# Decoder layer on eight cores: the first two projection blocks' codes come as int32 over SyncE's queue and are centred by VectorE

## The chip, the cores and the metric

The kernel runs on the 8 cores of one Trainium2 chip. Each core works on its own 4 of the 32 sequences with a full copy of the weights; the cores never talk to each other. The time is device microseconds (us) of the slowest core, and runs are told by their median.

## The reference

One decoder layer on `x` (32 sequences of 64 tokens, 512 wide): grouped-query attention with 32 query heads and 8 key/value heads of 128, then a cross attention on a context, then a gated feed-forward layer, each followed by a residual and a layer norm. The attention weights are integer codes 0 to 15 with one scale for each 128 input rows:

```python
def _dequant(codes, scales):
    w = codes.astype(jnp.float32) - 8.0
    return w * jnp.repeat(scales, GS, axis=0)      # GS = 128
q = hidden_states @ _dequant(q_codes, q_scales)    # k and v alike
q, k = _rope(q), _rope(k)
attn = softmax(einsum('bhqd,bhkd->bhqk', q, k) * HD ** -0.5 + causal)
out = einsum('bhqk,bhkd->bhqd', attn, v)
x = _layernorm(x + out @ _dequant(o_codes, o_scales))
x = _layernorm(x + xattn(ctx, x, ctx))
x = _layernorm(x + ffn(x))                         # ternary weights
```

## The kernel before

**Work and tiles.** A core has 256 tokens (`TOK`). The attention runs over 8 groups `g`, one for each key/value head; a group has 6 blocks of 128 weight columns (`BLOCKS`: query heads 0 to 3, key 4, value 5). A block's codes lie in `w[:, g]` as 4 chunks (`KC`) of 128x128, so a block is 512 columns (`BLOCK_W`) of `w`, and a group is 3072. The activations are kept as a high and a low f16 part, `xh` and `xl`, made from `x32` in two halves (`X_HALVES`, 2 chunks of 4 each): ScalarE casts a half to `xh` (line 488), VectorE subtracts it from `x32` for `xl` (line 628).

**A block.** TensorE multiplies the codes (less 8, exact in f16) with `xh` and `xl`, in two units of two chunks each (lines 861 and 862, "project"; unit 2b uses the first half of x, unit 2b+1 the second). The scales come afterwards: ScalarE scales the first chunk's sum ("scale", line 505), VectorE adds the other three ("sum", line 661: c = 1, 2, 3). Only three PSUM banks (`ring`) hold units, so a unit waits until the sums of the unit three before it are read (`free_bank`).

**Codes.** They arrive by GpSimd's queue (`load_qkv`, line 394), which turns int32 into f16 on the way. Groups 0 and 1 come in three pieces of two blocks each (1024 columns, semaphores `w_in0_0` to `w_in1_2`), later groups in one. VectorE then subtracts 8 piece by piece (`center`, line 622), which raises `centered`; TensorE waits for `centered` ahead of each unit.

**Queues.** SyncE's queue (line 364) sends the two halves of x, later `s_parts` (the output scales, split in two f16 parts by ScalarE and GpSimd, lines 491 to 494 and 412, written to DRAM) and from it `s_rows` (line 373), which VectorE reads at "scale_low" (line 669). ScalarE's queue sends the output scales `s32` (shown as s), the projection scales `sc_qkv`, the rotary `table`, `ident` and `mask32` (lines 482 to 485). GpSimd's queue sends all codes.

**Order.** Each engine takes its instructions in the order that the table `AT` gives (times of a plan, for sorting alone); every engine is in order, so a wait stops all behind it. ScalarE makes `identb`, `ident_unit` and `mask` (step "mask", lines 508 to 511) between the scales of the third and the fourth block. All three constants share one semaphore, `const_in`, which is waited for at 48, that is for all three. Ahead of the first unit TensorE runs 11 matmuls on zeros (`hold_clock`, line 845).

Of the kernel before, what the change touches and what calls it, by code (L numbers as in the profile page):

```python
# [28 lines left out]

F32 = mybir.dt.float32  # L30
F16 = mybir.dt.float16
BF16 = mybir.dt.bfloat16
ALU = mybir.AluOpType
# [16 lines left out]
BLOCK_W = KC * HD  # L50
QKV_W = BLOCKS * BLOCK_W
OUT_W = REP * HID
PIECE = 2
PIECES = BLOCKS // PIECE
# [6 lines left out]
X_HALVES = (slice(0, KC // 2), slice(KC // 2, KC))  # L61
# [111 lines left out]
def decoder_layer(nc, w_qkv, w_out, s_qkv, s_out, s_parts, x_t, ctx_nat, ctx_tr, w_ffn, a_gate, a_up, a_down,  # L173
                  table_d, mask_d, ident_d, out_d):
    with ExitStack() as ctx:
        def sb(name, shape, dt):
            return ctx.enter_context(nc.sbuf_tensor(name, shape, dt))
# [71 lines left out]
        un = pt[:].rearrange("p a t c -> p a (t c)").rearrange("p a (n c) -> p a n c", n=KC)  # L249
        r2 = sb("r2", [P, TILES, HID], F32)  # L250
        x1h, x1l = (a[:].rearrange("p k c -> p (k c)").rearrange("p (t f) -> p t f", t=TILES) for a in (xh, xl))

# [24 lines left out]
        residual_added = sem("residual_added")  # L277
        const_in, scale_in, s32_in = sem("const_in"), sem("scale_in"), sem("s32_in")
        ctx_in, ctx_turned_in, small_in = sem("ctx_in"), sem("ctx_turned_in"), sem("small_in")
        consts, xh_ready, xl_ready, centered = sem("consts"), sem("xh_ready"), sem("xl_ready"), sem("centered")  # L280
# [71 lines left out]
        def rotate(engine, out, par, pair, m):  # L352
# [4 lines left out]
                table[:, 2 + m, :].unsqueeze(1).unsqueeze(1).to_broadcast([P, 2, SEQS, SEQ]), ALU.mult)  # L357

        block = ctx.enter_context(nc.Block())

        @block.sync
        def _(sp):
            for arrived, ks in zip(x_in, X_HALVES):
                sp.dma_start(x32[:, ks, :], x_t[:, ks, :]).then_inc(arrived, 16)
            sp.wait_ge(s_split, 2)
# [23 lines left out]
        def _(pool):  # L389
            def load_qkv(g):  # L390
                width = QKV_W // len(w_in[g])
                for i, arrived in enumerate(w_in[g]):
                    cols = slice(i * width, (i + 1) * width)
                    pool.dma_start(w[:, g, cols], w_qkv[g, :, cols]).then_inc(arrived, 16)
# [18 lines left out]
            for what, g, i in order("load", "cross_q", "finish_q", "normalise", "context_low", "context_turned_low"):  # L413
# [6 lines left out]
                elif what == "cross_q":  # L420
                    pool.wait_ge(block_sum, BLOCKS * g + QUERY[2 * i + 1] + 1)
                    if g == 0:
                        pool.wait_ge(const_in, 48)
                    if g >= 1:
# [56 lines left out]
        def _(act):  # L481
            act.dma_start(s32[:], s_out).then_inc(s32_in, 16)
            act.dma_start(sc_qkv[:], s_qkv).then_inc(scale_in, 16)
            for dst, src in ((table, table_d), (ident, ident_d), (mask32, mask_d)):
                act.dma_start(dst[:], src).then_inc(const_in, 16)
            for arrived, ks in zip(x_in, X_HALVES):
                act.wait_ge(arrived, 16)
                nc.scalar.activation(xh[:, ks, :], x32[:, ks, :], ACT.Copy).then_inc(xh_ready, 1)

            act.wait_ge(s32_in, 16)  # L490
            nc.scalar.activation(s_top[:], s32[:], ACT.Copy, scale=S_UNIT).then_inc(s_top_ready, 1)
            nc.scalar.activation(s_unit[:], s32[:], ACT.Copy, scale=S_UNIT).then_inc(s_top_ready, 1)
            act.wait_ge(s_top_ready, 1)
            nc.scalar.activation(s16[:, 0, :], s_top[:], ACT.Copy).then_inc(s_split, 1)
            act.wait_ge(scale_in, 16)
            for what, g, i in order("scale", "center_out", "mask", "exp", "swap_q", "swap_k", "copy_v", "copy_p", "split_high", "context",
# [10 lines left out]
                elif what == "mask":  # L507
                    act.wait_ge(const_in, 48)
                    nc.scalar.activation(identb[:], ident[:], ACT.Copy)
# [108 lines left out]
        def _(dve):  # L618
            def center(g, i):
                dve.wait_ge(w_in[g][i % len(w_in[g])], 16)  # L620
                cols = slice(i * PIECE * BLOCK_W, (i + 1) * PIECE * BLOCK_W)
                nc.vector.tensor_scalar(w[:, g, cols], w[:, g, cols], -8.0, None,
                                        ALU.add).then_inc(centered, 1)

            nc.vector.memset(idle, 0.0).then_inc(idle_ready, 1)
            for n, ks in enumerate(X_HALVES):
                dve.wait_ge(xh_ready, n + 1)
                nc.vector.tensor_tensor(xl[:, ks, :], x32[:, ks, :], xh[:, ks, :], ALU.subtract).then_inc(xl_ready, 1)
            dve.wait_ge(scale_in, 16)
            for what, g, i in order("center", "sum", "scale_low", "scale_high", "cross_k", "cos_k", "cos_q",  # L630
                                    "finish_k", "top", "inverse", "split_low"):
                par = g % 2
                if what == "center":
                    center(g, i)
                elif what == "sum":
# [38 lines left out]
                elif what in ("cross_k", "cos_k"):  # L674
                    dve.wait_ge(block_sum, BLOCKS * g + K + 1)
                    if g == 0:
                        dve.wait_ge(const_in, 48)
                    m, out, done = (1, k_js[:], k_crossed) if what == "cross_k" else (0, k_rot[:, par], k_rotated)
# [7 lines left out]
                elif what == "cos_q":  # L686
                    dve.wait_ge(block_sum, BLOCKS * g + QUERY[2 * i + 1] + 1)
                    if g == 0:
                        dve.wait_ge(const_in, 48)
                    if g >= 2:  # L690
# [144 lines left out]
        def _(pe):  # L835
# [14 lines left out]
            for what, g, i in order("project", "scores", "turn_v", "turn_p", "values", "output", "residual_0", "residual_1"):  # L850
                par = g % 2
                if what == "project":
                    block_i, half = i // 2, i % 2
                    pe.wait_ge(centered, PIECES * g + block_i // PIECE + 1)
                    unit_n = 2 * BLOCKS * g + i
# [45 lines left out]
                elif what == "turn_v":  # L901
                    pe.wait_ge(block_sum, BLOCKS * g + V + 1)
                    pe.wait_ge(exp_ready, 2 * g + 2)
                    if g == 0:
                        pe.wait_ge(const_in, 48)
                    for t in range(TILES):
# [233 lines left out]
```

## Time and profile before

| | |
|---|---|
| median of 3 runs | 214.49 us (214.45 to 215.43) |
| the profiled execution | 215.74 us |
| its span (core 7, the slowest) | 213.9 us |
| spans of the eight cores | 209.1 to 213.9 us |
| TensorE / VectorE / ScalarE / GpSimd busy | 86% / 78% / 65% / 41% of the span |

The profiled execution's time holds 1.84 us that lie outside core 7's span. Lines of the profile are those of the kernel before. "Landing" is the time from an instruction that issues a transfer to the arrival of its last part. In the timeline a line gives start, duration, engine, source line, operation, what is written from what is read, and in brackets how long the engine stood idle before it and what ended that.

### The profile page before, as it was taken

To read this page: it belongs to the slowest core of one execution; us is meant where nothing else is said; L and a number is where in the kernel's file an instruction comes from. 1 tells how busy PE (TensorE), PEld (TensorE's weight loads), DVE (VectorE), ACT (ScalarE), POOL (GpSimd) and SP (SyncE) were. 2 spreads that over 40 slices of the span, in tenths; PEclk is the share of its full clock that TensorE was granted. 3 is DMA by queue.
4 is the path that set the end of the run, shared out by engine and by line. 5 is a ranking of instruction groups with operands and counts; after the bars stand their busy time and mean duration, and the time that the engine had idled before them with its cause. 6 is when DMAs were issued, how large, how long until landed. Compare 5 with 4: busy or idle time off the path is not lost.

```text
span 213.9 us, 4581 instructions; the slowest of 8 cores (209.1 to 213.9 us)
## 1 busy us (share of the span) xinstructions
PE 184.8 (86%) x1544; PEld 126.2 (59%) x1544; DVE 167.8 (78%) x368; ACT 139.6 (65%) x369; POOL 87.2 (41%) x99
## 2 busy tenths in 40 slices
PE   7187776879999999999999979999699888999970
PEld 2055564656856766767667546444377776787840
DVE  0369989999999999999999985426898986443384
ACT  3426669789699598697795995741699974433420
POOL 8306264272473462552634543127478731000002
PEclk9979999999999999999999996799999999999997
DMA  5999999999799999999992710004999950000002
GB/s 121 164 176 165 170 162 234 151 233 184 137 136 179 182 183 159 190 253 170 209 171 61 139 62 0 0 3 64 148 152 152 193 111 0 3 0 3 0 3 98
DMA packets 7942, 26.32 MB, mean 123 GB/s; under 512 B 1168, under 2 KB 1616, under 8 KB 7920
## 3 DMA queue, kind: packets, MB, share of 16 engines
q0 software_dynamic: 3744, 14.81, 42.9%
q1 hardware_dynamic: 3552, 10.83, 23.1%
q10 hardware_dynamic: 624, 0.39, 0.9%
q8 instruction: 13, 0.21, 0.4%
q14 instruction: 9, 0.07, 0.1%
HBM read 40.25 MB, written 0.59 MB: 191 GB/s over the span
## 4 chain that ended last, share of the span: by engine, by line
PE 71%; DVE 9%; ACT 7%; issue 6%; DMA 4%; POOL 1%; POOLq 0%; DVEq 0%; ACTq 0%
PE ring L861 10%; PE ring L862 9%; PE ps_s L897 7%; PE acc L882 6%; PE acc L883 6%; PE acc L884 6%; DMA w<-in_w_qkv 4%; PE ps_o L926 3%; PE acc L1021 2%; PE acc L994 2%; ACT prob L524 2%; PE ring L972 2%; PE acc L1022 2%; PE ring L1013 2%; PE ring L1012 2%
## 5 line engine op out<-in xcount | busy, mean ns | idle before, releaser
L861 PE MATMUL ring<-xh,w 128*128 128x256 f16 x192 | 46.0, 277 | 13.8 <-issue 8.5
L661 DVE SCALAR_TENSOR_TENSOR part<-ring,sc_qkv,part 128x256 f32<-128x256 f32 x96 | 45.1, 476 | 3.1 <-ACT part L505 2.3
L862 PE MATMUL ring<-xl,w 128*128 128x256 f16 x192 | 46.0, 277 | 0.0
L505 ACT ACTIVATE part<-ring,sc_qkv 128x256 f32<-128x256 f32 x48 | 23.2, 484 | 25.8 <-PE ring L862 25.6
L430 POOL TENSOR_TENSOR q_rot<-q_rot,q_sw 128x512 f32<-128x512 f32 x16 | 20.9, 1306 | 39.2 <-ACT q_sw L533 29.8
L861 PEld LDWEIGHTS ring<-xh,w 128*128 128x128 f16 x192 | 19.4, 101 | 27.6 <-issue 18.8
L354 POOL TENSOR_TENSOR q_js<-q_all,table 128x512 f32<-128x512 f32 x16 | 20.3, 1270 | 24.2 <-DVE q_all L661 23.5
L882 PE MATMUL acc<-wo,oh 128*128 128x512 f16 x64 | 25.3, 395 | 0.1
L883 PE MATMUL acc<-wo_low,oh 128*128 128x512 f16 x64 | 25.3, 395 | 0.0
L884 PE MATMUL acc<-wo,ol 128*128 128x512 f16 x64 | 25.2, 394 | 0.0
L524 ACT ACTIVATE prob<-ps_s,top 128x64 f32<-128x64 f32 x64 | 19.4, 331 | 2.7 <-DVE top L701 2.6
L533 ACT ACTIVATE q_sw<-q_js 64x512 f32<-64x512 f32 x32 | 20.2, 630 | 0.9
L862 PEld LDWEIGHTS ring<-xl,w 128*128 128x128 f16 x192 | 19.0, 99 | 2.5
L452 POOL TENSOR_TENSOR rstd<-meanvar,minus_half 128x1 f32<-128x1 f32 x6 | 3.9, 644 | 38.0 <-DVE meanvar L723 38.0
L606 ACT ACTIVATE pn<-ring,ag 128x128 f32<-128x128 f32 (+1 forms) x20 | 7.6, 379 | 16.0 <-PE ring L1013 16.0
L897 PEld LDWEIGHTS ps_s<-k_rot,q_rot 128*128 128x128 f32 x128 | 16.4, 200 | 0.3
L897 PE MATMUL ps_s<-k_rot,q_rot 128*128 128x64 f32 x128 | 16.0, 281 | 0.0
L545 ACT ACTIVATE wo<-wo 128x2048 f16<-128x2048 f16 x8 | 15.6, 1952 | 0.0
L661 DVE SCALAR_TENSOR_TENSOR q_all<-ring,sc_qkv,part 128x256 f32<-128x256 f32 x32 | 15.2, 475 | 0.1
L524 ACT ACTIVATION_READ_ACCUMULATOR prob<-ps_s,top 128x1 f32 x64 | 14.3, 224 | 0.0
L1013 PE MATMUL ring<-xl,w 128*128 128x128 f16 (+1 forms) x80 | 11.8, 224 | 0.0
L1012 PE MATMUL ring<-xh,w 128*128 128x128 f16 (+1 forms) x80 | 11.8, 224 | 0.0
(143 smaller groups left out, 461.4 us busy)
## 6 DMA issues: line engine op xcount, KB each, us to landing
s_rows<-s_parts SPq DMA_DIRECT2D x8, 1024.0 KB, 18.6
w<-in_w_qkv POOLq DMA_DIRECT2D x6, 768.0 KB, 16.1
wo<-in_w_out POOLq DMA_DIRECT2D x8, 512.0 KB, 18.5
w<-in_w_ffn POOLq DMA_DIRECT2D x5, 768.0 KB, 18.3
w<-in_w_qkv POOLq DMA_DIRECT2D x6, 256.0 KB, 12.0
x<-in_x_t SPq DMA_DIRECT2D x2, 256.0 KB, 4.8
x<-in_ctx_nat SPq DMA_DIRECT2D x1, 512.0 KB, 19.5
ct<-in_ctx_tr SPq DMA_DIRECT2D x1, 512.0 KB, 23.3
```

The costliest lines, as they stand in the source:

```text
L354: return engine.tensor_tensor(out.rearrange("p s h q -> p h s q"), q_all[:, par, 2 * pair:2 * pair + 2, :].rearrange("p h (s q) -> p h s q ...
L430: nc.gpsimd.tensor_tensor(q_rot[:, par, i], q_rot[:, par, i], q_sw[:, i], ALU.add).then_inc(q_final, 1)
L505: nc.scalar.activation(part[:, n % 3, 0, :], ring[2 * n % RING][:, 0:TOK], ACT.Copy, scale=sc_qkv[:, g, i, 0:1]).then_inc(act_scaled, 1)
L524: ins = nc.scalar.activation(prob[:, par, n, :], ps_s[:, n * SEQ:(n + 1) * SEQ], ACT.Exp, bias=top[:, par, n:n + 1], accum_out=total[:, pa ...
L533: nc.scalar.activation(q_sw[upper:upper + HALF, i], q_js[lower:lower + HALF, i], ACT.Copy).then_inc(q_swapped[i], 1)
L661: nc.vector.scalar_tensor_tensor(out, ring[(2 * n + c // 2) % RING][:, c % 2 * TOK:(c % 2 + 1) * TOK], sc_qkv[:, g, block_i, c:c + 1], par ...
L861: nc.tensor.matmul(out, lhs, by_sequence(xh[:, c, :]), start=True, stop=False)
L862: m = nc.tensor.matmul(out, lhs, by_sequence(xl[:, c, :]), start=False, stop=True)
L882: nc.tensor.matmul(acc[j][:], oh[:, par, j, h, :], high, start=False, stop=False)
L883: nc.tensor.matmul(acc[j][:], oh[:, par, j, h, :], low, start=False, stop=False)
L884: ins = nc.tensor.matmul(acc[j][:], ol[:, par, j, h, :], high, start=False, stop=end)
L897: ins = nc.tensor.matmul(ps_s[:, n * SEQ:(n + 1) * SEQ], q_rot[:, par, pair, s].rearrange("p h q -> p (h q)"), k_rot[:, par, s * SEQ:(s + ...
```

## The change

The first two blocks of group 0 no longer come over GpSimd's queue. SyncE's queue sends, in this order: first half of x, block 0's codes as int32, second half of x, block 1's codes as int32, `ident`, `mask32`. The int32 codes land in the tile `r2`, which nothing else uses until the end of the cross attention. VectorE turns each block into f16 and subtracts 8 in one instruction, between the two `xl` steps and behind them. Block 0 has its own semaphore, `first_centered`; block 1 raises `centered`. `table` keeps ScalarE's queue and has its own semaphore. ScalarE's `s_top` moves between its two casts of x.

```diff
+        codes = r2[:].rearrange("p t f -> p (t f)").bitcast(I32)
...
-            for arrived, ks in zip(x_in, X_HALVES):
-                sp.dma_start(x32[:, ks, :], x_t[:, ks, :]).then_inc(arrived, 16)
+            for i, ks in enumerate(X_HALVES):
+                sp.dma_start(x32[:, ks, :], x_t[:, ks, :]).then_inc(x_in[i], 16)
+                sp.dma_start(codes[:, block_cols(i)], w_qkv[0, :, block_cols(i)]).then_inc(codes_in[i], 16)
+            for dst, src in ((ident, ident_d), (mask32, mask_d)):
+                sp.dma_start(dst[:], src).then_inc(const_in, 16)
...
                 for i, arrived in enumerate(w_in[g]):
+                    if g == 0 and i == 0:
+                        continue
...
-            for dst, src in ((table, table_d), (ident, ident_d), (mask32, mask_d)):
-                act.dma_start(dst[:], src).then_inc(const_in, 16)
-            for arrived, ks in zip(x_in, X_HALVES):
-                act.wait_ge(arrived, 16)
+            act.dma_start(table[:], table_d).then_inc(table_in, 16)
+            x_high(0)
             act.wait_ge(s32_in, 16)
             nc.scalar.activation(s_top[:], s32[:], ACT.Copy, scale=S_UNIT).then_inc(s_top_ready, 1)
+            x_high(1)
...
                 nc.vector.tensor_tensor(xl[:, ks, :], x32[:, ks, :], xh[:, ks, :], ALU.subtract).then_inc(xl_ready, 1)
+                dve.wait_ge(codes_in[n], 16)
+                nc.vector.tensor_scalar(w[:, 0, block_cols(n)], codes[:, block_cols(n)], -8.0, None,
+                                        ALU.add).then_inc((first_centered, centered)[n], 1)
...
                 if what == "center":
-                    center(g, i)
+                    if g or i:
+                        center(g, i)
...
-                    pe.wait_ge(centered, PIECES * g + block_i // PIECE + 1)
+                    if g == 0 and block_i == 0:
+                        pe.wait_ge(first_centered, 1)
+                    else:
+                        pe.wait_ge(centered, PIECES * g + block_i // PIECE + 1)
```

The waits for `const_in` become `table_in` 16 where the table is read, and `const_in` 32 where `ident` and `mask32` are.

VectorE, its first instructions, before (`w_in0_0` is the piece with blocks 0 and 1, `w_in0_1` that with blocks 2 and 3):

```order
L625 MEMSET idle 128x256
L628 TENSOR_TENSOR xl<-x,xh 128x512 [waits xh_ready] x2
L622 TENSOR_SCALAR w<-w 128x1024 [waits w_in0_0,scale_in]
L661 SCALAR_TENSOR_TENSOR part<-ring,sc_qkv,part 128x256 [waits act_scaled]
L622 TENSOR_SCALAR w<-w 128x1024 [waits w_in0_1]
L661 SCALAR_TENSOR_TENSOR part<-ring,sc_qkv,part 128x256 [waits sums,first_sum]
```

VectorE, the same place with the change (`codes_in0` and `codes_in1` are the int32 codes of block 0 and block 1; `r` is the tile `r2`):

```order
L639 MEMSET idle 128x256
L642 TENSOR_TENSOR xl<-x,xh 128x512 [waits xh_ready]
L644 TENSOR_SCALAR w<-r 128x512 [waits codes_in0]
L642 TENSOR_TENSOR xl<-x,xh 128x512 [waits xh_ready]
L644 TENSOR_SCALAR w<-r 128x512 [waits codes_in1]
L679 SCALAR_TENSOR_TENSOR part<-ring,sc_qkv,part 128x256 [waits act_scaled,scale_in]
L636 TENSOR_SCALAR w<-w 128x1024 [waits w_in0_1]
L679 SCALAR_TENSOR_TENSOR part<-ring,sc_qkv,part 128x256 [waits sums,first_sum]
```

The first sum (of block 0) stands behind both centerings, so it now waits for block 1's codes.

SyncE's queue, before, up to the first `s_rows`:

```order
L364 DMA x<-in_x_t 128x512 x2
L366 DMA s_parts<-s 32x2x512 [waits s_split]
L373 DMA s_rows<-s_parts 128x2x2048 [waits s_sent]
```

SyncE's queue, the same place with the change:

```order
L370 DMA x<-in_x_t 128x512
L371 DMA r<-in_w_qkv 128x512
L370 DMA x<-in_x_t 128x512
L371 DMA r<-in_w_qkv 128x512
L373 DMA ident<-in_ident_d 128x128
L373 DMA mask<-in_mask_d 128x64
L375 DMA s_parts<-s 32x2x512 [waits s_split]
L382 DMA s_rows<-s_parts 128x2x2048 [waits s_sent]
```

The second half of x moves from the second to the third place, and `ident`, `mask32` and `s_parts` stand behind both blocks of codes.

## Rows read from the trace of the kernel before

**Rows 1.** Spans and granted TensorE clock of two cores.
```profile
core 2: 210.0 us, clock 0.988
core 7: 213.9 us, clock 0.971
```

**Rows 2.** Core 7's chain, its start: start, length, piece.
```profile
1.25 8.60 DMA w<-in_w_qkv
9.95 0.62 DVE w L622
10.62 0.40 PE ring L861
```

**Rows 3.** The "scores" step's first matmul (line 893), eight times, on core 2, then on core 7.
```profile
L893 PE MATMUL ps_s<-mask,identb x8: 376/379/379, 25.9 to 126.8; 128*128 128x512 bf16 x8
...
L893 PE MATMUL ps_s<-mask,identb x8: 376/379/379, 27.6 to 128.6; 128*128 128x512 bf16 x8
```

**Rows 4.** Busy time by stretch, core 7: PE, PEld, DVE, ACT, POOL, clock, DMA share, GB/s.
```profile
10.60:13.50 2.90, 2.88 (x14) 2.08 (x15) 1.21 (x3) 0.58 (x2) 0.00 (x0) 0.50 1.03 160
13.50:24.00 10.50, 7.26 (x56) 4.84 (x54) 9.79 (x24) 5.92 (x13) 3.77 (x3) 1.00 1.05 172
```

**Rows 5.** DMA issues of core 7: count, KB of one, us to landing.
```profile
x<-in_x_t SPq DMA_DIRECT2D x1, 256.0 KB, 3.3
x<-in_x_t SPq DMA_DIRECT2D x1, 256.0 KB, 6.2
sc_qkv<-in_s_qkv ACTq DMA_DIRECT2D x1, 96.0 KB, 6.4
table<-in_table_d ACTq DMA_DIRECT2D x1, 128.0 KB, 8.2
ident<-in_ident_d ACTq DMA_DIRECT2D x1, 64.0 KB, 9.5
mask<-in_mask_d ACTq DMA_DIRECT2D x1, 32.0 KB, 11.7
s_parts<-s SPq DMA_DIRECT2D x1, 64.0 KB, 6.7
```

**Rows 6.** When these and the first `s_rows` were issued, core 7, timeline.
```profile
0.74 0.85 SPq L364 DMA_DIRECT2D x<-in_x_t  x2
1.18 0.44 ACTq L483 DMA_DIRECT2D sc_qkv<-in_s_qkv  x1
2.61 0.54 ACTq L485 DMA_DIRECT2D mask<-in_mask_d  x1
10.30 0.33 SPq L366 DMA_DIRECT2D s_parts<-s  x1
17.00 1.16 SPq L373 DMA_DIRECT2D s_rows<-s_parts  x2
```

**Rows 7.** Queues of core 7 from 1 to 4 us: packets, MB, share of 16 engines.
```profile
q1 hardware_dynamic: 238, 0.44, 48.8%
q10 hardware_dynamic: 99, 0.10, 18.3%
```

**Rows 8.** The same from 7.5 to 14 us.
```profile
q0 software_dynamic: 498, 0.91, 91.0%
q10 hardware_dynamic: 353, 0.15, 13.0%
```

**Rows 9.** Timeline of core 7: VectorE and ScalarE around the first blocks.
```profile
9.95 0.61 DVE L622 TENSOR_SCALAR w<-w 128x1024 f16<-128x1024 f16 x1 [1.22 <-DMA w<-in_w_qkv]
12.27 0.48 DVE L661 SCALAR_TENSOR_TENSOR part<-ring,sc_qkv,part 128x256 f32<-128x256 f32 x1 [1.71 <-ACT part L505]
12.67 0.42 DVE L622 TENSOR_SCALAR w<-w 128x1024 f16<-128x1024 f16 x1
13.91 0.48 DVE L661 SCALAR_TENSOR_TENSOR part<-ring,sc_qkv,part 128x256 f32<-128x256 f32 x1 [0.43 <-ACT part L505]
15.89 0.30 ACT L509 ACTIVATE identb<-ident 128x128 bf16<-128x128 f32 x1
```

**Rows 10.** VectorE's `xl` step, and its first read of `s_rows`, timeline of core 7.
```profile
8.04 0.69 DVE L628 TENSOR_TENSOR xl<-x,xh 128x512 f16<-128x512 f32 x1 [2.21 <-ACT xh L488]
37.55 1.22 DVE L669 TENSOR_TENSOR wo_low<-wo,s_rows 128x2048 f16<-128x2048 f16 x1
```

**Rows 11.** Landing of the first `s_rows` on core 7.
```profile
DMA to landing us min/median/max: 19.0/19.0/19.0
```

**Rows 12.** VectorE's first sum on core 4, timeline.
```profile
9.78 0.48 DVE L661 SCALAR_TENSOR_TENSOR part<-ring,sc_qkv,part 128x256 f32<-128x256 f32 x1 [1.42 <-ACT part L505]
```

More of the change, by code:

```diff
@@ L30 @@
 F32 = mybir.dt.float32
+I32 = mybir.dt.int32
 F16 = mybir.dt.float16
@@ L278, in decoder_layer @@
         const_in, scale_in, s32_in = sem("const_in"), sem("scale_in"), sem("s32_in")
+        table_in, codes_in, first_centered = sem("table_in"), [sem("codes_in0"), sem("codes_in1")], sem("first_centered")
         ctx_in, ctx_turned_in, small_in = sem("ctx_in"), sem("ctx_turned_in"), sem("small_in")
@@ L357, in rotate, with block_cols @@
                 table[:, 2 + m, :].unsqueeze(1).unsqueeze(1).to_broadcast([P, 2, SEQS, SEQ]), ALU.mult)
+        def block_cols(i):
+            return slice(i * BLOCK_W, (i + 1) * BLOCK_W)
         block = ctx.enter_context(nc.Block())
@@ L422, in _ @@
                     if g == 0:
-                        pool.wait_ge(const_in, 48)
+                        pool.wait_ge(table_in, 16)
                     if g >= 1:
@@ L483, in _, with x_high @@
             act.dma_start(sc_qkv[:], s_qkv).then_inc(scale_in, 16)
-            for dst, src in ((table, table_d), (ident, ident_d), (mask32, mask_d)):
-                act.dma_start(dst[:], src).then_inc(const_in, 16)
-            for arrived, ks in zip(x_in, X_HALVES):
-                act.wait_ge(arrived, 16)
+            act.dma_start(table[:], table_d).then_inc(table_in, 16)
+            def x_high(i):
+                ks = X_HALVES[i]
+                act.wait_ge(x_in[i], 16)
                 nc.scalar.activation(xh[:, ks, :], x32[:, ks, :], ACT.Copy).then_inc(xh_ready, 1)
+            x_high(0)
             act.wait_ge(s32_in, 16)
             nc.scalar.activation(s_top[:], s32[:], ACT.Copy, scale=S_UNIT).then_inc(s_top_ready, 1)
+            x_high(1)
             nc.scalar.activation(s_unit[:], s32[:], ACT.Copy, scale=S_UNIT).then_inc(s_top_ready, 1)
@@ L507, in _ @@
                 elif what == "mask":
-                    act.wait_ge(const_in, 48)
+                    act.wait_ge(const_in, 32)
                     nc.scalar.activation(identb[:], ident[:], ACT.Copy)
@@ L676, in _ @@
                     if g == 0:
-                        dve.wait_ge(const_in, 48)
+                        dve.wait_ge(table_in, 16)
                     m, out, done = (1, k_js[:], k_crossed) if what == "cross_k" else (0, k_rot[:, par], k_rotated)
@@ L688, in _ @@
                     if g == 0:
-                        dve.wait_ge(const_in, 48)
+                        dve.wait_ge(table_in, 16)
                     if g >= 2:
@@ L904, in _ @@
                     if g == 0:
-                        pe.wait_ge(const_in, 48)
+                        pe.wait_ge(const_in, 32)
                     for t in range(TILES):
```

## The prediction

> **What bounds the kernel now.** I read the spans of the cores first. Core 7 is the slowest and core 2 is 3.9 us shorter [rows 1]. The chain of waits of core 7 begins with a transfer: the first piece of codes takes 8.60 us to land, VectorE centres it from 9.95 us, and the first real matmul starts at 10.62 us [rows 2]. Does such a delay last to the end? The "scores" matmuls say so: core 7 starts its first one 1.7 us after core 2 (27.6 against 25.9) and its last one 1.8 us after (128.6 against 126.8) [rows 3]. So a microsecond at the start is a microsecond at the end; the rest of core 7's lag comes later and isn't touched here. Why it lasts is seen by stretch: from 13.5 to 24 us VectorE is busy 9.79 of 10.5 us [rows 4]. It is the engine that sets the pace once the sums begin, and 0.7 us in that stretch is all it could catch up.
>
> So the question is when VectorE's dense run of sums begins. On core 7 the centering starts at 9.95, block 0's first sum at 12.27, block 1's first sum at 13.91 after 0.43 us of idling for ScalarE's scaling [rows 9]. From the end of centering (9.95 + 0.61 = 10.56) to the first sum is 1.71 us: one unit of matmuls, all of it at the 1.2 GHz level (granted clock 0.50 from 10.6 to 13.5 us, after the engine had sat idle) [rows 4], and one scaling.
>
> **What sets the landings.** Until 4 us only the two hardware queues move data: SyncE's passes 238 packets in 48.8% of 16 engines x 3 us = 23.4 us, which is 98 ns for a packet of up to 2048 bytes [rows 7]. That is fast: the first half of x lands at 0.74 + 3.3 = 4.04 us. Then GpSimd's converting transfers start, and the picture changes. The second half of x is issued 0.44 us after the first but lands at 7.4 us, `sc_qkv` at 7.6, `ident` far behind, and the 32 KB of `mask32` at 2.61 + 11.7 = 14.3 us [rows 5, 6]. From 7.5 to 14 us the small packets of ScalarE's queue (353 of them, 13.0% of 104 us, 38 ns each) go at a rate like that of GpSimd's (498 packets, 91.0% of the time, 190 ns each) [rows 8]. So a hardware packet waits for about one converting packet each time. A transfer of 128 rows gives each of 16 engines 8 packets; from `sc_qkv` (7.6) to `mask32` (14.3) are three transfers, 24 turns, 6.7 us: **0.28 us a turn** on the slowest engine.
>
> **The change part by part.**
>
> *First half of x, block 0.* The first half keeps its place. Block 0's codes (256 KB) take the place of the second half of x, same size and issue time: they land at 7.4 us on core 7. Centering ends by 8 us, the first unit follows. This is early but wins nothing by itself, since VectorE's first sum now stands behind block 1's centering in the program.
>
> *Second half of x.* Now third. From 7.4 us it needs 8 turns beside `table` on the other queue: a turn of 0.28 plus its own packet of 0.098 is 0.38, times 8 is 3.0 us: it lands at 10.4 us instead of 7.4. Cast and subtraction (some 1.3 us, the subtraction 0.69 [rows 10]) end by 11.7 us. They lie beside the next transfer and cost nothing; with that cover gone they would delay unit 1.
>
> *Block 1's codes.* Fourth. ScalarE's queue is then empty, so a turn is 0.28 + 0.098 - 0.038 = 0.34, times 8 is 2.7 us: **landing at 13.1 us**. Wake-up 0.1 (9.85 to 9.95 [rows 2]). Centering 512 columns of 4 bytes isn't in the trace; its bounds are 0.42 us (same operation, 1024 columns of 2 bytes [rows 9]) and 0.69 us (512 columns of 4 bytes, two operands [rows 10]). I take 0.42, the same operation over as many bytes in; the other end adds 0.3. Then a unit and a scaling as before, 1.71 us. Block 1's first sum starts at 13.1 + 0.1 + 0.42 + 1.71 = 15.3 us instead of 13.91: **+1.4 us**. Block 0's sums and the centering of blocks 2 and 3 fill the time from 13.6 on: three instructions of 0.4 to 0.5 us, no longer than the 1.71. Below nothing is possible too: the same sum gives no change for a landing at 11.7 us. A strict order across both queues is the far end, a rival below.
>
> *GpSimd's queue* loses its first transfer, so the piece with blocks 2 and 3 moves into a place that landed at 9.85 us, and shares 16 turns with SyncE's packets of 0.1 us: about 11 us, ahead of its reader at 14. One issue less on GpSimd (some 0.6 us) is hidden by its long idling. In bytes read nothing changes, so the later pieces stay where they were.
>
> *VectorE's work:* two centerings of 0.42 replace one. The first lies in idle time, the second is counted. ScalarE's `s_top` move is free: it fills time ahead of the second half of x.
>
> *`ident`, `mask32`* now follow block 1's codes: 16 turns of 0.28 are 4.5 us, landing at 17.6. ScalarE wants them at 15.89 [rows 9], now 17.3. The next scalings queue behind that wait, but TensorE is a block ahead; 0 to 0.3, taken as 0.1 us. `table` has its own semaphore and lands by 11.
>
> *`s_parts`, `s_rows`.* `s_parts` landed at 17.0, 2.7 us after `mask32`; now about 20.3. The first `s_rows` is issued 3.3 us later than 17.00, and landed after 19.0 us, at 36.0 [rows 6, 11]; now 39.3. VectorE reads it at 37.55 [rows 10], with the shift of 1.5 at 39.0. That is 0 to 0.3 us, and I take 0: the slack is nearly used up, and this is what is late next.
>
> **The sum** is 1.4 + 0.1 = +1.5 us. The profiled execution took 215.74 us, so against its own time it is 217.2; it stood 1.25 us above the median of 214.49, and against that the forecast is **216.0 us**. The even cores lose more (core 4's first sum starts at 9.78 [rows 12], near 12 now), but they have 2 to 4 us to spare.
>
> **The rule weighed.** The rows show two hardware queues and GpSimd's sharing the engines, but not surely how the two hardware queues share among themselves: `sc_qkv` landed 0.2 us after the second half of x, and `s_parts`, issued at 10.30 on an empty queue, landed only after `mask32` of the other queue [rows 5, 6]. The Trainium skill (DMA: Bandwidth & Descriptors, "Queues, rings and completion order") says that each engine takes turns between the queues that have work. By turns block 1's codes land at 13.1; by one common line they would land later, as the next part works out. The same page ("Rules for kernel authors") says that spreading transfers over the issuing engines doesn't add bandwidth, which speaks against a gain here.
>
> **The rivals.**
>
> *A common line in order of issue* (slower still). Then block 1's codes stand in line where `mask32` stood before: two 2048-byte transfers among the three, 16 x 0.06 = 0.9 us more, landing at 15.2 us. The sum becomes 15.2 - 11.7 = +3.5; `mask32` adds up to 1: about **218.5 us**. For it: `s_parts` and `sc_qkv` above. Against: `s_parts` may just have started slowly, being on an engine full of converting packets.
>
> *Block 1's codes land ahead of 11.7 us* (faster). The price of sharing may fall on the small packets only, or GpSimd's missing first transfer may leave gaps. If a queue full of 2048-byte packets kept the pace of the first 4 us, the second half of x would land at about 8.4 and the codes at 9.4 to 10. Then block 1's first sum starts about 1.7 us earlier, and the end with it: **212.8 us**. It decides at 11.7 us: every microsecond below is a gain. For it: before 4 us the queue was that fast. Against: from then on no hardware transfer was, and the 2048-byte `x` itself took until 7.4. The skill's "Issuing engine by pattern" on the same page calls the hardware queues generally faster; by that rule this rival would win.
>
> *It comes out even.* If the turns overlap better than 24 on the slowest engine suggest, say 0.2 instead of 0.34 for block 1's, the landing is 10.4 + 1.6 = 12.0 us: +0.3 us, **214.8 us**. The change would do what it says and move nothing, because VectorE starts its sums when it did.
>
> **How the numbers follow.** Chances: 0.43 for the forecast, 0.18 for the common line, 0.19 for codes ahead of 11.7, 0.20 for even. A measurement of this kernel can tell about 0.5% (1.1 us) from no change. Of the forecast's own spread (0.7 to 2.3 us over the median) a quarter lies within 0.5%; the common line is slower in full; the even case is nearly all within. That makes 0.20 faster, 0.31 the same, 0.49 slower. The range takes the faster rival's near end and the common line: 213.0 to 218.6 us.
>
> **What would show it.** Right: the issue rows give landings near 7.4, 10.4 and 13.1 us for block 0's codes, the second half of x and block 1's codes; the first sum of block 0 waits for DMA `r` and starts near 13.6, block 1's near 15.3; `s_parts` lands past 19 us; the first "scores" matmul of core 7 starts at about 29. Wrong: block 1's codes land before 11.7 us on the odd cores, or after 15; ScalarE waits over 1 us for `mask32`; VectorE waits for `s_rows` at line 669's successor; or the first sums come later and the "scores" matmuls don't.

## The result, and the profile after

The change makes the kernel **slower**: 217.86 us (median of four runs, 217.07 to 218.35) against 214.75 (four runs, 214.45 to 215.43). The ratio is 1.0137, with a 95% interval of 1.0096 to 1.0178. The forecast was 216.0 in a range of 213.0 to 218.6: the direction held and the time lies inside the range, but the loss is 3.1 us where 1.5 were forecast. Medians and ranges in this document are of all executions of a kernel; the ratios leave out those in which the cores of one half of the chip or of both ran slower at a lower granted clock.

The profiled execution after took 217.76 us. First its spans, by core:

```profile
core 2: 215.9 us, clock 0.950
core 3: 215.9 us, clock 0.975
core 4: 213.8 us, clock 0.969
core 7: 214.4 us, clock 0.967
```

Core 7 was the slowest before [rows 1], and grew by 0.5 us only. Core 2 grew by 5.9. So a single slowest core is a poor yardstick here: the mean over the eight spans went from 211.35 to 214.51 us, +3.2, close to the median's +3.1.

Core 3's chain of waits, from its start (start, us, what):

```profile
2.10 11.83 DMA r<-in_w_qkv
13.95 0.61 DVE w L644
...
14.61 0.39 PE ring L882
```

It begins with the transfer that stands fourth on SyncE's queue, block 1's codes. Before, it began with GpSimd's first piece [rows 2]. Core 7's transfers, one row each in order of issue (the last number is us from issue to landing; SyncE issues its four at 0.74, 1.17, 1.64 and 2.10 us):

```profile
x<-in_x_t SPq DMA_DIRECT2D x1, 256.0 KB, 5.8
r<-in_w_qkv SPq DMA_DIRECT2D x1, 256.0 KB, 8.1
x<-in_x_t SPq DMA_DIRECT2D x1, 256.0 KB, 10.9
r<-in_w_qkv SPq DMA_DIRECT2D x1, 256.0 KB, 12.4
```

The landings are 6.5, 9.3, 12.5 and 14.5 us. What VectorE and GpSimd made of them, from core 7's timeline (start, us, what, and in brackets the idling before it and what ended that):

```profile
9.34 0.43 DVE L644 TENSOR_SCALAR w<-r 128x512 f16<-128x512 int32 x1 [1.38 <-DMA r<-in_w_qkv]
13.18 0.69 DVE L642 TENSOR_TENSOR xl<-x,xh 128x512 f16<-128x512 f32 x1 [3.42 <-ACT xh L500]
14.53 0.65 DVE L644 TENSOR_SCALAR w<-r 128x512 f16<-128x512 int32 x1 [0.66 <-DMA r<-in_w_qkv]
15.10 0.47 DVE L679 SCALAR_TENSOR_TENSOR part<-ring,sc_qkv,part 128x256 f32<-128x256 f32 x1
...
16.82 0.48 DVE L679 SCALAR_TENSOR_TENSOR part<-ring,sc_qkv,part 128x256 f32<-128x256 f32 x1 [0.52 <-ACT part L519]
...
13.75 1.14 POOL L423 TENSOR_TENSOR s<-s_unit,s_top 32x512 f16<-32x512 f32 x1 [7.95 <-ACT s_unit L506]
```

Block 1's first sum starts at 16.82 us, 2.9 later than before [rows 9]. On all eight cores it starts 2.4 to 4.6 us later, 3.3 on average: the whole loss, as a mean over the cores, is there already at this point. The codes that came by the other queue are in place early, and VectorE has centred block 0 by 9.8; it then idles until the second half of x is there.

Does the delay last to the end? The "scores" matmuls again (durations in ns, then first and last start), cores 2 and 7:

```profile
L914 PE MATMUL ps_s<-mask,identb x8: 376/379/380, 30.1 to 131.4; 128*128 128x512 bf16 x8
...
L914 PE MATMUL ps_s<-mask,identb x8: 376/379/379, 30.9 to 131.6; 128*128 128x512 bf16 x8
```

Core 7's first one is 3.3 us later and its last one 3.0 [rows 3]. Core 2's are 4.2 and 4.6 later. Nothing of it is caught up there, as the prediction held. That core 7's span grew by 0.5 us only comes from what lies behind: from its last "scores" matmul to the end it took 85.3 us before and 82.8 now. Before, it had a stretch at the 1.2 GHz level from about 130 to 136 us (granted clock 0.80 from 126 to 132 us, 0.63 from 132 to 138); in the change the clock is 1.00 there.

Two more rows matter, the stretches of the start on core 4 (us; busy time of PE, PEld, DVE, ACT, POOL with counts; granted clock, DMA share, GB/s):

```profile
10.60:13.50 2.90, 0.23 (x2) 0.20 (x3) 0.69 (x1) 1.74 (x4) 0.50 (x1) 0.50 1.07 194
13.50:17.00 3.50, 2.67 (x12) 1.25 (x10) 2.70 (x7) 0.76 (x2) 0.64 (x1) 0.50 1.10 178
17.00:20.80 3.80, 3.65 (x20) 2.37 (x20) 3.02 (x8) 2.38 (x6) 1.27 (x1) 0.67 1.06 188
```

TensorE stood nearly idle until 13.5 us, and its granted clock is at the 1.2 GHz level from there to past 17. TensorE is busy 6.3 of the next 7.3 us and VectorE 5.7: in this stretch TensorE sets the pace, and VectorE waits for it by way of ScalarE's scaling. Before, the 1.2 GHz level ended at about 13.5 us on core 7 [rows 4], but on cores 1 and 3 it filled most of 13.5 to 17 us too (granted clock 0.56 and 0.65). The granted clock can also miss such a stretch: core 3 of the change shows 1.00 from 13.5 to 17 us, yet its matmuls of 256 columns take 421 ns there, as core 4's do (418), where experiment 3's on core 4 take 273.

### The profile page after: what moved, and what is told of

It reads as the page before. It is cut to its first block, busy times and chain, and to the rows that moved or that the text cites. A ratio compares the mean times of both kernels' runs of the same rounds, so it can differ in the third digit from the quotient of the medians.

```text
span 215.9 us, 4583 instructions; the slowest of 8 cores (212.8 to 215.9 us)
## 1 busy us (share of the span) xinstructions
PE 186.2 (86%) x1544; PEld 127.6 (59%) x1544; DVE 168.2 (78%) x369; ACT 139.5 (65%) x369; POOL 86.4 (40%) x98
## 4 chain that ended last, share of the span: by engine, by line
PE 71%; DVE 8%; ACT 6%; issue 6%; DMA 5%; POOL 1%; SPq 1%; POOLq 0%; DVEq 0%; ACTq 0%
PE ring L882 11%; PE ring L883 9%; PE ps_s L918 7%; PE acc L903 6%; DMA r<-in_w_qkv 5%; PE acc L904 5%; PE acc L905 5%; PE ps_o L947 3%; PE acc L1015 2%; PE acc L1042 2%; ACT prob L538 2%; PE ring L993 2%; PE acc L1043 2%; PE ring L1034 2%; PE ring L1033 2%
## 5 line engine op out<-in xcount | busy, mean ns | idle before, releaser
L882 PE MATMUL ring<-xh,w 128*128 128x256 f16 x192 | 48.7, 289 | 14.3 <-issue 7.3
L883 PE MATMUL ring<-xl,w 128*128 128x256 f16 x192 | 48.6, 289 | 0.0
L441 POOL TENSOR_TENSOR q_rot<-q_rot,q_sw 128x512 f32<-128x512 f32 x16 | 20.8, 1297 | 40.8 <-ACT q_sw L547 31.4
L882 PEld LDWEIGHTS ring<-xh,w 128*128 128x128 f16 x192 | 20.1, 105 | 28.5 <-issue 19.0
L357 POOL TENSOR_TENSOR q_js<-q_all,table 128x512 f32<-128x512 f32 x16 | 20.3, 1270 | 22.4 <-DVE q_all L679 21.7
L903 PE MATMUL acc<-wo,oh 128*128 128x512 f16 x64 | 24.8, 387 | 0.1
L904 PE MATMUL acc<-wo_low,oh 128*128 128x512 f16 x64 | 24.8, 387 | 0.0
L905 PE MATMUL acc<-wo,ol 128*128 128x512 f16 x64 | 24.7, 386 | 0.0
L883 PEld LDWEIGHTS ring<-xl,w 128*128 128x128 f16 x192 | 19.7, 103 | 3.2
L679 DVE SCALAR_TENSOR_TENSOR q_all<-ring,sc_qkv,part 128x256 f32<-128x256 f32 x32 | 15.2, 476 | 0.1
```

What stands on the lines that cost most here:

```text
L357: return engine.tensor_tensor(out.rearrange("p s h q -> p h s q"), q_all[:, par, 2 * pair:2 * pair + 2, :].rearrange("p h (s q) -> p h s q ...
L441: nc.gpsimd.tensor_tensor(q_rot[:, par, i], q_rot[:, par, i], q_sw[:, i], ALU.add).then_inc(q_final, 1)
L679: nc.vector.scalar_tensor_tensor(out, ring[(2 * n + c // 2) % RING][:, c % 2 * TOK:(c % 2 + 1) * TOK], sc_qkv[:, g, block_i, c:c + 1], par ...
L882: nc.tensor.matmul(out, lhs, by_sequence(xh[:, c, :]), start=True, stop=False)
L883: m = nc.tensor.matmul(out, lhs, by_sequence(xl[:, c, :]), start=False, stop=True)
L903: nc.tensor.matmul(acc[j][:], oh[:, par, j, h, :], high, start=False, stop=False)
```

## The experiments

The theory (A in the expectations): SyncE's third and fourth transfers wait, packet by packet, for GpSimd's converting packets, and the landing of block 1's codes sets the start of VectorE's sums. Against it stand: (B) SyncE's queue is slow by itself, whatever GpSimd does; (C) `ident` and `mask32` behind the codes cost the time; (D) TensorE's clock does; (E) the place of the centering in VectorE's order does; (F) int32 codes and their centering do. All ratios are to the kernel before, run on the same chip.

**1. GpSimd starts later.** In the changed kernel GpSimd waits for block 1's codes before its first transfer:

```diff
+            pool.wait_ge(codes_in[1], 16)
             load_qkv(0)
```

> The changed kernel, but GpSimd holds its first transfer back until block 1's codes have landed. Theory A (hardware packets wait their turn behind GpSimd's converting ones): with those gone the queue keeps the early pace of about 100 ns a packet, so block 1's codes land by 6.5 us instead of 13.9 to 14.6, and the first sum starts by 8. GpSimd's pieces come some 4 us later than before, so blocks 2 and 3 set the pace: 213 to 217 us. Rival B (the hardware queue is slow by itself once several transfers stand in it): block 1's codes still land after 11 us and the time is over 219.

Measured: 221.26 us (220.26 to 222.07), ratio 1.0328 [1.0288, 1.0369]. Core 5's SyncE transfers two, three and four:

```profile
r<-in_w_qkv SPq DMA_DIRECT2D x1, 256.0 KB, 6.9
x<-in_x_t SPq DMA_DIRECT2D x1, 256.0 KB, 7.4
r<-in_w_qkv SPq DMA_DIRECT2D x1, 256.0 KB, 7.7
```

On the eight cores block 1's codes land 8.8 to 9.8 us into the span, against 13.2 to 14.8 in the change. So GpSimd's traffic is worth 3.7 to 5.7 us of this landing, by core. The gap between the second and the fourth landing says it without the spread of the start: 1.7 to 2.1 us on the eight cores here, 4.5 to 6.8 in the change. For the third and the fourth transfer B falls. It does not fall for the second: with no packet of GpSimd's on the engines that one still landed at 7.1 to 8.1 us (6.9 to 9.9 in the change). So the prediction's reading that GpSimd's transfers hold back the second place from 4 us on isn't borne out, and what sets this landing is open. My "by 6.5" and the first sum "by 8" were missed with it. The edit takes away GpSimd's packets as such; whether plain packets in their place would delay as much as converting ones was not tested. The time itself came out far above what I expected, and core 5's VectorE shows why:

```profile
11.19 0.48 DVE L680 SCALAR_TENSOR_TENSOR part<-ring,sc_qkv,part 128x256 f32<-128x256 f32 x1 [0.44 <-ACT part L520]
15.40 0.80 DVE L637 TENSOR_SCALAR w<-w 128x1024 f16<-128x1024 f16 x1 [3.72 <-DMA w<-in_w_qkv]
```

The first sum is early, and then blocks 2 and 3, held back by the added wait, are missing for 3.7 us. On this core TensorE stands idle from 13.5 to 17 us, and its clock is at the 1.2 GHz level for most of 17 to 20.8 (0.55 granted). The landing moved as A says; the time is no test of it.

**2. `ident` and `mask32` back on ScalarE's queue.**

```diff
-            for dst, src in ((ident, ident_d), (mask32, mask_d)):
-                sp.dma_start(dst[:], src).then_inc(const_in, 16)
...
+            for dst, src in ((ident, ident_d), (mask32, mask_d)):
+                act.dma_start(dst[:], src).then_inc(const_in, 16)
```

> The changed kernel with ident and mask back on ScalarE's queue behind the table. Theory A: block 1's codes land as late as in the change or some 0.5 us later (two queues share for longer), the mask lands 3 to 4 us earlier, and the time stays within 0.6 us of the change, 217 to 218.5. Rival C (the moved constants and the s_parts behind them make the loss): 215 to 216 us.

Measured: 218.57 us (217.86 to 219.51), ratio 1.0208 [1.0163, 1.0253]: no gain. On core 5 `mask32` now lands at 15.0 us instead of 18.2 in the change, and it helps nobody. C falls.

**3. TensorE kept busy through the gap.** `hold_clock` issues 28 dummy matmuls instead of 11.

```diff
-            hold_clock(idle, ps_o, 11)
+            hold_clock(idle, ps_o, 28)
```

> The changed kernel with 28 instead of 11 matmuls on zeros at the start, so that TensorE works until about 13.1 us and then does both units of block 0. Theory A with the clock as a small part: the granted clock is 1.0 from block 1 on; block 1's first sum starts 0.4 to 0.5 us earlier, the end 0.5 to 1.2 us earlier than the change, 216.7 to 217.4. Rival D (the 10.2 us at half clock are the loss): 215 us or less.

Measured: 216.66 us (216.46 to 217.07), ratio 1.0118 [1.0091, 1.0146]; that is 1.2 us below the change's median. The two ratios' intervals overlap; against experiment 2 on the same chip (1.0208), which differs from the change in the constants' queue only, the gain is clear. Core 4's three stretches:

```profile
10.60:13.50 2.90, 0.60 (x4) 0.32 (x4) 1.33 (x3) 2.02 (x4) 1.14 (x1) 1.00 1.03 193
13.50:17.00 3.50, 2.33 (x19) 1.60 (x20) 3.28 (x9) 1.20 (x4) 0.27 (x1) 1.00 1.14 176
17.00:20.80 3.80, 2.47 (x21) 1.52 (x19) 3.66 (x9) 2.82 (x7) 2.27 (x3) 1.00 1.06 183
```

With the clock at the 2.4 GHz level on this core VectorE gets 3.28 + 3.66 = 6.94 us of work into the 7.3 us, against 5.72 in the change. That difference of 1.2 us isn't the clock's alone: on this core the codes landed 0.9 us earlier than in the change (centering at 12.86 against 13.78). Counted from that centering to the first "scores" matmul, the landing drops out: 15.4 us here, 16.6 in the change, so 1.2 us on this core. Core 4 is also one of two (0 and 4) where the level was restored. The others stay at the 1.2 GHz level for much of 13.5 to 17 us, as core 7:

```profile
13.50:17.00 3.50, 2.89 (x12) 1.43 (x12) 2.40 (x6) 0.99 (x3) 0.87 (x1) 0.56 1.13 184
```

There (cores 1, 2, 3, 5 and 7) the same count gives a gain of 0.3 to 0.6 us. So what the added matmuls give back is 0.3 to 1.2 us, by core. The run as a whole fixes it no better: 1.2 us by the medians, 0.4 by the ratios of the change and of this run, 1.9 against experiment 2; and in the profiled execution the codes landed 0.3 us earlier than in the change's, as a mean over the cores. D, that the clock is all of the loss, falls as far as this run reaches: 1.2% is left, but with the clock only partly restored. This is a term that the prediction did not have.

**4. Only `ident` and `mask32` moved, in the kernel before.** They follow x on SyncE's queue, `table` gets its own semaphore.

```diff
+            for dst, src in ((ident, ident_d), (mask32, mask_d)):
+                sp.dma_start(dst[:], src).then_inc(const_in, 16)
...
-            for dst, src in ((table, table_d), (ident, ident_d), (mask32, mask_d)):
-                act.dma_start(dst[:], src).then_inc(const_in, 16)
+            act.dma_start(table[:], table_d).then_inc(table_in, 16)
```

> The kernel before with nothing changed but ident and mask, which go on SyncE's queue behind x (the codes come by GpSimd as before). Theory A: no difference beyond 0.5 us, 214.3 to 215.3. Rival C (the moved constants make the loss): 216 us or more. If the two hardware queues share by turns, ident and mask land 2 to 3 us earlier than before (by 11.5 us), since table then goes beside them; if they are one line in order of issue, mask lands near 14 again.

Measured: 214.21 us (213.52 to 214.97, ten runs), ratio 0.9989 [0.9961, 1.0018]: no difference. It also bears on how the two hardware queues share. Core 5, `table` issued at 1.66 us on one queue, `ident` at 1.65 and `mask32` at 2.12 on the other:

```profile
table<-in_table_d ACTq DMA_DIRECT2D x1, 128.0 KB, 9.5
...
ident<-in_ident_d SPq DMA_DIRECT2D x1, 64.0 KB, 8.3
mask<-in_mask_d SPq DMA_DIRECT2D x1, 32.0 KB, 10.7
```

`ident` lands 1.2 us ahead of `table`. That alone decides nothing: the two were issued within 0.01 us of each other, and in experiment 1 `ident`, fifth on SyncE's queue, landed ahead of the third and the fourth of the same queue (core 7: 7.6 against 8.1 and 8.8 us). The test is `mask32`. It stands last of the same transfers as before, so in one line by order of issue it would land as before. It lands 1.1 to 2.7 us earlier on each of the eight cores (11.0 to 13.2 against 12.9 to 14.6; core 5: 12.8 against 14.2), and 0.5 us of that is its earlier issue. Turns had promised 2 to 3 us. This speaks against a common line. It fits what the Trainium skill (DMA: Bandwidth & Descriptors, "Queues, rings and completion order") states, that each DMA engine takes turns between the queues that have work.

**5. Block 1's centering behind block 0's first sum** in VectorE's order.

```diff
+                if n == 0:
+                    center_codes(0)
...
+                    if g == 0 and i == 0:
+                        center_codes(1)
```

> The changed kernel, but VectorE centres block 1 behind block 0's first sum instead of ahead of it. Theory A (the landing of block 1's codes sets the pace, not the place of the wait in the program): block 0's first sum starts 1 us earlier, block 1's first sum stays at landing + 2.2 to 2.4 us, and the time stays within 0.6 us of the change, 217.2 to 218.3. Rival E (the in-order wait ahead of the first sum is the loss): 215.5 to 216.5.

Measured: 218.25 us (217.69 to 218.29), ratio 1.0177 [1.0153, 1.0202], as the change. On core 7 the codes landed at 15.3 us, and the sum that now stands ahead of them starts at 15.40 us. That VectorE waits in order costs nothing, because the second half of x, without which block 0 isn't whole, is itself only just in. One row is worth keeping:

```profile
15.80 0.42 DVE L641 TENSOR_SCALAR w<-r 128x512 f16<-128x512 int32 x1
```

0.42 us here, 0.65 in the change on the same core. GpSimd's subtraction for `s16` ran from 14.49 to 15.64 us this time and was over.

**6. The kernel before with 20 dummy matmuls** instead of 11, to see whether the clock is worth anything there.

> The kernel before with 20 instead of 11 matmuls on zeros, so that TensorE works until 9.8 us. If the clock at the start costs time in the kernel before as well: the stretch at half clock from 10 us goes or shrinks, block 1's first sum starts 0.5 to 0.8 us earlier, 213.8 to 214.3. If the clock falls anyway, or the even cores' later start (their codes are centred by 8.5 us) counts: 214.6 to 215.2.

Measured: 214.33 us (213.09 to 216.55, twelve runs), ratio 0.9984 [0.9959, 1.0009]: none that can be measured. On cores 1, 3 and 5 much of 10.6 to 13.5 us stays at the 1.2 GHz level (0.55 to 0.63). On core 7 it is gone from the start [rows 4] and comes later, in its clock row (slices of 5.3 us) and in the stretch from 31 to 36 us:

```profile
PEclk9999996999999999999999999999999999999996
...
31.00:36.00 5.00, 3.56 (x19) 2.44 (x18) 4.00 (x11) 3.96 (x11) 1.87 (x2) 0.68 0.96 187
```

In the kernel before, more dummies are no gain.

**7. int32 for block 0 alone**, still between the halves of x. GpSimd sends block 1 (128 KB of float16) first, the constants are on ScalarE's queue.

```diff
+                if i == 0:
                     sp.dma_start(codes[:, block_cols(i)], w_qkv[0, :, block_cols(i)]).then_inc(codes_in[i], 16)
...
-                    if g == 0 and i == 0:
-                        continue
-                    cols = slice(i * width, (i + 1) * width)
+                    cols = slice(i * width, (i + 1) * width) if g or i else block_cols(1)
```

> The change for block 0 alone: SyncE sends first half of x, block 0's int32 codes, second half of x; GpSimd sends block 1's codes as its first transfer (half of the piece of before); ident and mask are back on ScalarE's queue. Theory A: block 1's codes land at 8 to 9.5 us (8 packets of half the size for each engine, first in GpSimd's line), but the second half of x is third on its queue and lands near 10 to 11, so unit 1 waits for xl until 12, block 0's first sum starts at 12.5 to 13.5 and the time is 214.8 to 216. Rival F (any int32 transfer by SyncE is paid in full): 217 or more.

Measured: ratio 1.0094 [1.0063, 1.0124], +2.0 us; I had expected 1.6 at most. (The profiled execution, from which the rows are, took 214.59 us, the fastest of nine, so it shows less of the delay than the median.) Block 1's codes come by GpSimd at 9.9 us, in time. On core 7:

```profile
10.96 0.69 DVE L641 TENSOR_TENSOR xl<-x,xh 128x512 f16<-128x512 f32 x1 [2.07 <-ACT xh L499]
11.57 1.26 DVE L643 TENSOR_SCALAR w<-w 128x512 f16<-128x512 f16 x1
...
14.46 0.48 DVE L678 SCALAR_TENSOR_TENSOR part<-ring,sc_qkv,part 128x256 f32<-128x256 f32 x1 [0.52 <-ACT part L518]
...
11.53 1.14 POOL L420 TENSOR_TENSOR s<-s_unit,s_top 32x512 f16<-32x512 f32 x1 [5.19 <-ACT s_unit L505]
```

VectorE waits for the second half of x, which is third in the queue and lands at 10.2 us. Then a centering of 512 float16 columns takes 1.26 us, as long as GpSimd's subtraction (L420) and a little more. It takes 1.26 us on all eight cores, where 0.28 is usual (experiment 9). Block 1's first unit waits for it, so by these rows some 1 us of delay is that wait.

**8. The first piece in two transfers of one block, no int32.** Each block is centred singly.

```diff
+                    if g == 0 and i == 0:
+                        for b in range(2):
+                            pool.dma_start(w[:, 0, block_cols(b)], w_qkv[0, :, block_cols(b)]).then_inc(codes_in[b], 16)
+                        continue
```

> No int32 transfer at all: GpSimd sends the first piece as two transfers of one block each, VectorE centres each by itself, TensorE waits for block 0's own semaphore (s_top stays between the casts as in the change). Theory A (who sends the first block decides, because the converting transfers start at 4 us and take their turn at once): block 0's codes land at 7 to 8.5 us, a little ahead of the 8 to 10 of before; the first sum still stands behind block 1's centering, whose landing is near that of the whole piece before or 0.3 us later. 213.8 to 214.9.

Measured: ratio 0.9989 [0.9971, 1.0008], no difference. On core 7 block 0's centering starts at 8.19 us and block 1's at 9.25, where before both started at 9.95. An earlier block 0 by itself is worth nothing that can be measured, as the prediction said of the change.

**9. As 7, with block 0's int32 codes behind both halves of x.**

```diff
-                if i == 0:
-                    sp.dma_start(codes[:, block_cols(i)], w_qkv[0, :, block_cols(i)]).then_inc(codes_in[i], 16)
+            sp.dma_start(codes[:, block_cols(0)], w_qkv[0, :, block_cols(0)]).then_inc(codes_in[0], 16)
```

> Block 0's int32 codes on SyncE's queue behind both halves of x instead of between them (block 1's come by GpSimd's first transfer, constants on ScalarE's queue). Theory A (whatever stands third on the queue comes some 3 us after the second place, and every sum waits for all of x and for both blocks): x lands as in the kernel before (by 5 to 7.4 us), block 0's codes near 8 to 10.5 us, where the second half of x was; the first unit follows at once instead of after cast and subtraction, so 0.5 to 1 us better than with block 0 between the halves: 214.3 to 215.5 us. Rival F (any int32 transfer by SyncE is paid in full): 216 or more.

Measured: 214.57 us (213.53 to 215.19, ten runs), ratio 0.9996 [0.9967, 1.0025]: even. Core 7:

```profile
9.68 0.79 DVE L643 TENSOR_SCALAR w<-r 128x512 f16<-128x512 int32 x1 [0.52 <-DMA r<-in_w_qkv]
10.38 0.28 DVE L643 TENSOR_SCALAR w<-w 128x512 f16<-128x512 f16 x1
...
13.81 0.48 DVE L678 SCALAR_TENSOR_TENSOR part<-ring,sc_qkv,part 128x256 f32<-128x256 f32 x1 [0.36 <-ACT part L517]
...
9.03 1.14 POOL L419 TENSOR_TENSOR s<-s_unit,s_top 32x512 f16<-32x512 f32 x1 [2.70 <-ACT s_unit L504]
```

Block 1's first sum is where it was before (13.81 against 13.91). Sending int32 by SyncE and converting on VectorE costs nothing when the transfer is third: it lands at 9.6 us, just ahead of the need. F falls, for one block. 7 against 9 prices the second half of x in third place at about 2 us, with the 1 us that VectorE waits for GpSimd in 7 (in 9 only core 7 waits at all, 0.4 us).

**10. The split piece of experiment 8, the constants of 4 and 16 dummy matmuls together.**

> No int32 transfer; the three edits that each measured 0.1 to 0.2% under the kernel before, together: GpSimd's first piece in two transfers of one block, ident and mask on SyncE's queue behind x, 16 instead of 11 matmuls on zeros. If these small gains are real and add up: 213.3 to 214.0 us, ratio 0.995 to 0.997. If they were noise or the same gain three times: ratio 0.998 to 1.001. Block 1's first sum on core 7 near 13 us.

Measured: 214.16 us (213.2 to 214.78, twelve runs), ratio 0.9976 [0.9952, 1.0000]. The lowest ratio of all, and at most 0.5% below the kernel before. It lies between the two outcomes that I had written down (0.995 to 0.997, and 0.998 to 1.001), so whether it beats the kernel before is not settled.

## Why the prediction was right in direction and short in size

**The mechanism held from the second landing on.** Experiment 1 shows that GpSimd's transfers delay SyncE's third and fourth (4.5 to 6.8 us from the second landing to the fourth, 1.7 to 2.1 without them); the chain starts with the fourth; the delay of the sums is found again in the "scores" matmuls; and with both halves of x first and block 1's codes back on GpSimd's queue (9) the loss is gone.

**The landings were put too early.** Core 7: block 0's codes at 9.3 us (forecast 7.4), the second half of x at 12.5 (10.4), block 1's codes at 14.5 (13.1). The step that missed is the first one, that block 0's codes land where the second half of x did. On core 7 this is the start's spread: the first half of x landed at 6.5 us, in the trace that the prediction read at 4.04. From there the two following transfers took 3.2 and 2.0 us, 5.2 together, where the turns of 0.38 and 0.34 us gave 5.7. On all eight cores block 1's codes land at 13.2 to 14.8 us, also on those (2, 4, 6) where block 0's were in by 7.1. There the two following transfers took 6.5 to 6.8 us, more than the 5.7. So the forecast of 13.1 lay at the best of the eight, and the sum of turns, nearly right on core 7, is short on these three.

**The centering was taken at 0.42 us and took 0.65.** I chose the end of the bounds with the same operation. Alone it is 0.42 to 0.43 us, as chosen (experiment 5). But GpSimd's subtraction for `s16` follows ScalarE's casts of x, so it moved to 13.75 to 14.89 us with the second half of x, and lay over the centering at 14.53. Before, it lay over the piece's centering in the same manner, 0.61 us against 0.42 [rows 9], a row that the prediction had and did not use.

Core 7's sum is then 14.5 (landing) + 0.03 + 0.65 + 1.64 (a unit and a scaling) = 16.82 us. Forecast: 13.1 + 0.1 + 0.42 + 1.71 = 15.3. Of the 1.5 us between, the landing is 1.4, the centering 0.2, wake-up and unit -0.1.

**TensorE's clock had no term** (experiment 3: 0.3 to 1.2 us, by core). The prediction counted the first unit at the 1.2 GHz level and nothing behind it. On core 7 this level lasted to about 13.5 us before [rows 4], over TensorE's first units; now it lasts to past 17 us, over the dense run. This cost is not one more part to add to those above: on core 7 the forecast's 1.4 us with the late landing and the centering already make the 2.9 us of block 1's first sum, and 3.0 us are there at the last "scores" matmul. How much of the loss would be left at a clock that never fell was not measured.

**The even cores had nothing to spare.** The prediction gave them 2 to 4 us. Block 1's first sum, which they had started at 11.4 to 12.5 us, now starts at 15.3 to 16.2, 3.7 to 4.6 us later, where the odd cores lose 2.4 to 2.9. The six cores for which the "scores" row exists (all but 0 and 6) start it at 30.1 to 31.1 us (core 2 went from 25.9 to 30.1), and core 2 with core 3 sets the end. Both show the 1.2 GHz level again in later stretches; core 2's:

```profile
36.50:42.00 5.50, 4.60 (x27) 3.50 (x28) 4.87 (x11) 4.38 (x7) 0.97 (x2) 0.69 0.99 159
132.00:138.00 6.00, 6.00 (x28) 3.37 (x28) 2.53 (x5) 3.96 (x18) 2.74 (x2) 0.72 0.00 0
```

Such later stretches were there before too, on other cores (core 7's at about 130 to 136 us). What sets them off was not found.

**Constants: nothing, for 0.1 forecast.** `mask32` lands at 18.8 us on core 3 (forecast 17.6). The cast that needs it and `ident` starts at 18.80, with no waiting in its row; the 2.06 us ahead are ScalarE's wait for TensorE, as said:

```profile
18.21 0.47 ACT L519 ACTIVATE part<-ring,sc_qkv 128x256 f32<-128x256 f32 x1 [2.06 <-PE ring L883]
18.80 0.31 ACT L523 ACTIVATE identb<-ident 128x128 bf16<-128x128 f32 x1
```

It has no slack left either; that it costs nothing is shown by experiments 2 and 4.

**`s_rows`: free, for a reason that I did not give.** I had it land at 39.3 us for a need at 39.0. On core 3 it was issued at 22.61, past the 20.3 that I forecast, and landed after 12.8 us, not 19.0, at 35.4; VectorE reads it at 41.3. The slack was not used up, it grew.

**The rivals.** "Ahead of 11.7 us" failed: no core's codes came before 13.2. Its argument, the pace of the first 4 us, and with it the rule that hardware queues are generally faster (the Trainium skill, DMA: Bandwidth & Descriptors, "Issuing engine by pattern"), does not hold beside converting transfers here; without them (experiment 1) the fourth lands at 9, and that is what the rule would need. "Even" needed turns of 0.2 us and got 0.25 on core 7 (2.0 us for eight), on a landing that was already 2 us late. The common line came nearer than the forecast, in time (218.5 against the measured 217.9) and in core 7's landing (15.2 against 14.5; the forecast said 13.1). What speaks against it is experiment 4. Its nearness proves no path: the forecast's sum starts from a second landing at 7.4 us that came at 9.3, and with that put right its turns give 15.0, so core 7's landing doesn't tell the two rules apart.

## What to carry to other kernels

A plain transfer behind others on a hardware queue isn't fast once converting transfers run: price it by what small transfers paid there before, and put first what the first unit of work needs as a whole (here both halves of x), because the second half of x in third place cost 2 us (a wait for GpSimd in it), and with block 1's codes in fourth place 3. When an edit lengthens an idle gap ahead of the matmuls, look at the granted clock behind the gap too: filling the gap gave back 0.3 to 1.2 us, by core. Read a landing at the start on all cores before a sum is built on one: the first transfer alone varied by nearly 3 us among them. Where a core's lead is called "to spare", check that the edit doesn't take the lead: here it did, on all four even cores.

## What the runs showed of the hardware

**VectorE's centering and GpSimd's work.** Where the centering starts during GpSimd's `s16` subtraction, it ends 0.29 us after that one's end in three kernels (core 7: the change, 15.18 against 14.89; experiment 9, 10.47 against 10.17; experiment 3, 14.66 against 14.37), with 0.28 to 0.49 us of it inside. In the kernel before it is so on cores 1, 3 and 5 (centerings of 1.32, 1.23 and 1.20 us where 0.42 is usual): a wait of 0.8 to 0.9 us ahead of the first matmul that no experiment here removes by itself. In experiment 7 it started 0.04 us after the subtraction, took 1.26 us and ended 0.16 after it. This is waiting, not slowing. A sum isn't held up: in experiment 5 one started on core 7 at 15.40 us, with the subtraction running until 15.64, and took its usual 0.48. The Trainium skill (SBUF — State Buffer, "Who interferes with whom") describes it as an exclusive lock of the port pair that the two engines share; the rows agree.

**SyncE's issues.** The first four transfers cost SyncE 0.37 to 0.43 us each, the fifth and sixth 1.59 and 1.36 (core 3 of the change), and 2.40 for the fifth on core 7:

```profile
2.10 0.43 SPq L371 DMA_DIRECT2D r<-in_w_qkv  x1
2.58 1.59 SPq L373 DMA_DIRECT2D ident<-in_ident_d  x1
4.21 1.36 SPq L373 DMA_DIRECT2D mask<-in_mask_d  x1
```

On cores 0, 4 and 6 of the change they cost 0.62 to 0.78 each. In experiment 4, where they are third and fourth, they cost 0.42 and 0.43, and so they do as fifth and sixth on core 7 of experiment 1 (0.43 each). So the place in the queue alone doesn't decide; what does is open. On SyncE nothing waits behind them here; on an engine with work it would be late by that.

**The first landing.** From its issue to its landing the first half of x takes 3.3 to 6.1 us before, 3.6 to 6.5 in the change, and 3.1 to 6.5 in experiment 1, where GpSimd sends nothing so early. So GpSimd's traffic doesn't make the spread. What decides it is open.
